# Grouped attention with three product buffers per engine and three resident groups, and an output projection that alternates its halves

### What is the reference?

```python
def _L1_attn_ref(x, w_qkvw, w_out):      # B, S, dim = x.shape; H, G = 16, 4
    qkvw = x @ w_qkvw
    chunks = jnp.split(qkvw, G, axis=-1)
    subs = [jnp.split(t, G, axis=-1) for t in chunks]
    q, k, v, w = (jnp.concatenate([subs[i][z] for i in range(4)], axis=0) for z in range(4))
    ...                                   # q, k, v, w in heads of HD = 4
    attn = jax.nn.softmax(q @ k.swapaxes(-2, -1) * HD ** (-0.5), axis=-1)
    o = (attn @ v).swapaxes(1, 2).reshape(B, S, dim)
    return o * w.reshape(B, S, dim) @ w_out

x = x + _L1_attn_ref(_layernorm(x, axis=-1), L1_attn_w_qkvw, L1_attn_w_out)
```

### Which lines change?

Each engine's products go into three buffers, taken in the order in which the engine writes them, over the whole run of groups and not restarted in each. The third pair of buffers lies in F, where the projections of three groups stay instead of four; the copy of a group's projections waits for the group three before it. The output projection is issued as one block after the second sums, with the two halves of 64 rows alternating.

```diff
+H4 = 3
+SLOTS4 = {RING_D: 3, RING_P: 3}
-        prodD, prodP = take(2, 2, 64, I4), take(2, 2, 64, I4)
+        prods = take(4, 2, 64, I4)
-        QK = F[:].rearrange("p two t s d -> p (two t s d)").rearrange("p (g z n) -> p g z n", g=G4, z=4)
+        F_flat = F[:].rearrange("p two t s d -> p (two t s d)")
+        QK = F_flat[:, 0:H4 * 4 * 4 * D].rearrange("p (g z n) -> p g z n", g=H4, z=4)
+        spare = F_flat[:, H4 * 4 * 4 * D:].rearrange("p (a i e j) -> p a i e j", a=2, i=2, j=I4)
+        prodD, prodP = ([prods[:, 2 * a], prods[:, 2 * a + 1], spare[:, a]] for a in range(2))
...
+        def order4(ring):
+
+            return [(kind, n if kind == "q" else n - 1, u) for n in range(GROUPS + 1) for kind, u in ring
+                    if (n < GROUPS if kind == "q" else n > 0)]
+
+        def slot4(ring, kind, n, u):
+
+            return order4(ring).index((kind, n, u)) % SLOTS4[ring]
+
+        def used4(ring, kind, n, u):
+
+
+            k = order4(ring).index((kind, n, u)) - SLOTS4[ring]
+            if k < 0:
+                return None
+            kind, n, u = order4(ring)[k]
+            return (s4_s, 8 * n + (u + 1)) if kind == "q" else (s4_o, 8 * n + (u + 1))
...
-            def out4(n, half):
+            def out4(n):
 
                 pe.wait_ge(s4_oT, n + 1)
-                lanes = slice(64 * half, 64 * half + 64)
                 for bb in range(2):
                     for r in range(4):
-                        mm = pe.matmul(bank[4 + half][:, bb * D:(bb + 1) * D],
-                                       oT4[lanes, r, bb].rearrange("p i r -> p (i r)"), wo4[lanes, r],
-                                       start=r == 0, stop=r == 3)
-                mm.then_inc(s4_y, 1)
+                        for half in range(2):
+                            lanes = slice(64 * half, 64 * half + 64)
+                            mm = pe.matmul(bank[4 + half][:, bb * D:(bb + 1) * D],
+                                           oT4[lanes, r, bb].rearrange("p i r -> p (i r)"), wo4[lanes, r],
+                                           start=r == 0, stop=r == 3)
+                            if bb == 1 and r == 3:
+                                mm.then_inc(s4_y, 1)
...
                 if W:
                     project4(n + 1, 1)
-                if C:
-                    out4(n - 2, 0)
                 if A:
                     sums4(n, 1)
+                if C:
+                    out4(n - 2)
                 if W:
                     project4(n + 1, 2)
-                if C:
-                    out4(n - 2, 1)
...
-                if at_least(m, G4):
-                    act.wait_ge(s4_ow, m - (G4 - 1))
+                if m >= H4:
+                    act.wait_ge(s4_ow, m - (H4 - 1))
```

More of the change, by code:

```diff
@@ L198, in build @@
         st4, mv4, rs4 = take(B, 6), take(B, 2), take(B, 2)
-        h4 = prodD.rearrange("p a b c d -> p (a b c d)").rearrange("p (s d) -> p s d", s=16)[:, 0:B]
+        h4 = prods[:, 0:2].rearrange("p a b c d -> p (a b c d)").rearrange("p (s d) -> p s d", s=16)[:, 0:B]
         XG = X[:].rearrange("p (q b h) g d -> p q b h g d", q=2, b=2)
-        QK = F[:].rearrange("p two t s d -> p (two t s d)").rearrange("p (g z n) -> p g z n", g=G4, z=4)
+        F_flat = F[:].rearrange("p two t s d -> p (two t s d)")
+        QK = F_flat[:, 0:H4 * 4 * 4 * D].rearrange("p (g z n) -> p g z n", g=H4, z=4)
+        spare = F_flat[:, H4 * 4 * 4 * D:].rearrange("p (a i e j) -> p a i e j", a=2, i=2, j=I4)
+        prodD, prodP = ([prods[:, 2 * a], prods[:, 2 * a + 1], spare[:, a]] for a in range(2))
         w4_raw = arena[:, ROT_AT:ROT_AT + 2 * 4 * D].rearrange("p (k n) -> p k n", k=KD)
@@ L254, in product4 @@
             if u in QK_D:
-                return prodD, RING_D.index(("q", u)) % 2, (s4_qD, 4 * n + (QK_D.index(u) + 1))
-            return prodP, RING_P.index(("q", u)) % 2, (s4_qP, 4 * n + (QK_P.index(u) + 1))
+                return prodD, slot4(RING_D, "q", n, u), (s4_qD, len(QK_D) * n + (QK_D.index(u) + 1))
+            return prodP, slot4(RING_P, "q", n, u), (s4_qP, len(QK_P) * n + (QK_P.index(u) + 1))
         def value4(n, u):
             if u in PV_D:
[L261 to L276, removed]
+                return prodD, slot4(RING_D, "v", n, u), (s4_vD, len(PV_D) * n + (PV_D.index(u) + 1))
+            return prodP, slot4(RING_P, "v", n, u), (s4_vP, len(PV_P) * n + (PV_P.index(u) + 1))
+        def order4(ring):
[9 more added lines that the diff above has]
+            return (s4_s, 8 * n + (u + 1)) if kind == "q" else (s4_o, 8 * n + (u + 1))
         def even_q4(n):
@@ L282, in products_qk @@
         def products_qk(eng, ring, prod, ready, n, A, V, u):
-            use = used4(ring, n, A, V, ring.index(("q", u)))
+            use = used4(ring, "q", n, u)
             if use is not None:
                 hold(eng, *use, held)
-            at, I, pos = ring.index(("q", u)) % 2, slice(2 * u, 2 * u + 2), n % G4
+            at, I, pos = slot4(ring, "q", n, u), slice(2 * u, 2 * u + 2), n % H4
             if ring is RING_D:
@@ L292, in products_qk @@
             ks = QK[:, pos, 1].rearrange("p (e j) -> p e j", j=I4)
-            eng.tensor_tensor(prod[:, at], qs.unsqueeze(3).broadcast_to([P, 2, 64, I4]),
+            eng.tensor_tensor(prod[at], qs.unsqueeze(3).broadcast_to([P, 2, 64, I4]),
                               ks.unsqueeze(1).broadcast_to([P, 2, 64, I4]), ALU.mult).then_inc(ready, 1)
         def products_pv(eng, ring, prod, ready, n, A, V, u):
-            use = used4(ring, n, A, V, ring.index(("v", u)))
+            use = used4(ring, "v", n - 1, u)
             if use is not None:
@@ L301, in products_pv @@
             hold(eng, s4_e, 8 * (n - 1) + (u + 1), held)
-            at, pos = ring.index(("v", u)) % 2, (n - 1) % G4
+            at, pos = slot4(ring, "v", n - 1, u), (n - 1) % H4
             ps = sc4[:, 2 * u:2 * u + 2].rearrange("p i c j -> p i (c j)")
             vs = QK[:, pos, 2].rearrange("p (d x) -> p d x", d=D4)
-            eng.tensor_tensor(prod[:, at].rearrange("p i (d c) j -> p i d (c j)", d=D4),
+            eng.tensor_tensor(prod[at].rearrange("p i (d c) j -> p i d (c j)", d=D4),
                               ps.unsqueeze(2).broadcast_to([P, 2, D4, C4 * I4]),
@@ L659, in sums4 @@
                     pe.wait_ge(s4_sub, 8 * n + (u - 1))
-                by_d = src[:, at].rearrange("p i (d c) j -> p d i (c j)", d=D4)
+                by_d = src[at].rearrange("p i (d c) j -> p d i (c j)", d=D4)
                 for d in range(D4):
@@ L935, in keep4 @@
                     act.copy(even_q4(m)[:, v // 2], src[:, :, 0])
-                act.copy(QK[:, m % G4].rearrange("p z (i e) -> p i z e", e=64)[:, 2 * v:2 * v + 2, 0:4:3], src[:, :, 0:4:3])
-                act.copy(QK[:, m % G4].rearrange("p z (e j) -> p j z e", j=I4)[:, 2 * v:2 * v + 2, 1:3],
+                act.copy(QK[:, m % H4].rearrange("p z (i e) -> p i z e", e=64)[:, 2 * v:2 * v + 2, 0:4:3], src[:, :, 0:4:3])
+                act.copy(QK[:, m % H4].rearrange("p z (e j) -> p j z e", j=I4)[:, 2 * v:2 * v + 2, 1:3],
                          src[:, :, 1:3]).then_inc(s4_wq, 1)
@@ L1302, in values4 @@
                 src, at, _ = value4(m, u)
-                dve.tensor_reduce(o4[:, (2 * u) % 8:(2 * u) % 8 + 2, u // 4], src[:, at], AX_X, ALU.add).then_inc(s4_o, 1)
+                dve.tensor_reduce(o4[:, (2 * u) % 8:(2 * u) % 8 + 2, u // 4], src[at], AX_X, ALU.add).then_inc(s4_o, 1)
             def total4(m, z):
@@ L1393, in s4 @@
                         dve.wait_ge(s4_ops, n - 1)
-                    dve.tensor_tensor(ow4, o4, QK[:, (n - 1) % G4, 3].rearrange("p (h a e) -> p a h e", h=2, e=64),
+                    dve.tensor_tensor(ow4, o4, QK[:, (n - 1) % H4, 3].rearrange("p (h a e) -> p a h e", h=2, e=64),
                                       ALU.mult).then_inc(s4_ow, 1)
```

### What does the profiler show before the change?

The page is one execution under the profiler, slowest core; times in us unless marked ns, Lnnn a source line. Parts: engine busy times, 40 slices in busy tenths (PEclk is TensorE's granted clock), DMA queues, the critical chain, the costliest instruction groups (busy, mean ns, idle before and its releaser), DMA issues.

```text
span 2688.6 us, 36435 instructions
## 1 busy us (share of the span) xinstructions
PE 2463.0 (92%) x11036; PEld 1502.7 (56%) x11036; DVE 1786.2 (66%) x3249; ACT 972.6 (36%) x2605; POOL 1614.4 (60%) x1411
## 2 busy tenths in 40 slices
PE   6888899999987999899999979998988888759998
PEld 3444466666654555466666645555555555436665
DVE  5888677777761333577777733335588888768886
ACT  2333255656551111456555631113222222112322
POOL 5666587777760112577777721114488877757774
PEclk9999999999997999999999989998999999869999
DMA  5000000000001000100000010010000000000000
GB/s 176 8 0 0 6 10 10 8 10 8 6 8 68 24 27 28 46 11 8 10 8 10 7 35 19 27 30 4 0 1 0 0 1 34 0 0 16 12 11 24
DMA packets 52350, 47.92 MB, mean 18 GB/s; under 512 B 4968, under 2 KB 49712, under 8 KB 51504
## 3 DMA queue, kind: packets, MB, share of 16 engines
q1 hardware_dynamic: 52272, 46.97, 5.6%
HBM read 23.64 MB, written 6.55 MB: 11 GB/s over the span
## 4 chain that ended last, share of the span: by engine, by line
PE 63%; POOL 14%; DVE 10%; issue 9%; DMA 1%; POOLq 1%; ACT 1%; SPq 0%; DVEq 0%; ACTq 0%
PE bank L517 12%; PE bank L590 10%; PE bank L662 7%; PE bank L600 6%; PE bank L510 5%; PE bank L490 5%; PE bank L500 5%; PE bank L560 4%; POOL arena L305 3%; POOL arena L1664 3%; DVE arena L1047 2%; PE bank L522 2%; PE bank L649 2%; PE bank L682 2%; DVE arena L1038 1%
## 5 line engine op out<-in xcount | busy, mean ns | idle before, releaser
L1558 POOL TENSOR_TENSOR arena<-arena 128x512 f32<-128x512 f32 x256 | 266.4, 1042 | 195.1 <-DVE arena L1114 195.1
L517 PE MATMUL bank<-arena 128*128 128x512 f32 x768 | 374.1, 612 | 5.1 <-DVE arena L1155 4.2
L590 PE MATMUL bank<-arena 128*128 128x512 f32 (+1 forms) x704 | 323.7, 605 | 1.0 <-DVE F L1137 1.0
L305 POOL TENSOR_TENSOR arena<-arena,F 128x2048 f32<-128x2048 f32 x56 | 257.8, 4612 | 96.6 <-PE bank L662 86.7
L662 PE MATMUL bank<-arena,ident 128*128 128x512 f32 x512 | 248.2, 630 | 53.8 <-DVE arena L1295 23.0
L840 ACT ACTIVATE arena<-arena 128x256 f32<-128x256 f32 x512 | 255.9, 502 | 88.0 <-DVE arena L1109 87.1
L1103 DVE TENSOR_TENSOR arena<-bank,arena 128x512 f32<-128x512 f32 x256 | 175.1, 684 | 129.1 <-PE bank L490 129.1
L1224 DVE SCALAR_TENSOR_TENSOR arena<-bank,arena 128x512 f32<-128x512 f32 x96 | 71.7, 748 | 255.1 <-ACT arena L904 255.1
L904 ACT ACTIVATE arena<-bank,arena 128x512 f32<-128x512 f32 x96 | 65.9, 687 | 431.8 <-PE bank L590 431.8
L590 PEld LDWEIGHTS bank<-arena 128*128 128x128 f32 (+1 forms) x704 | 134.2, 193 | 146.0 <-issue 139.6
L517 PEld LDWEIGHTS bank<-arena 128*128 128x128 f32 x768 | 138.7, 194 | 130.1 <-issue 125.4
(11 more groups left out here) (177 smaller groups left out, 5003.6 us busy)
## 6 DMA issues: line engine op xcount, KB each, us to landing
X<-in_x SPq DMA_DIRECT2D x8, 512.0 KB, 3.9
arena<-F SPq DMA_DIRECT2D x64, 64.0 KB
arena<-F SPq DMA_DIRECT2D x16, 256.0 KB
out<-X SPq DMA_DIRECT2D x8, 512.0 KB, 2.9
arena<-F SPq DMA_DIRECT2D x64, 63.5 KB
arena<-F SPq DMA_DIRECT2D x16, 254.0 KB
arena<-in_wqkv SPq DMA_DIRECT2D x2, 1536.0 KB, 7.2
arena<-in_w SPq DMA_DIRECT2D x2, 1386.0 KB, 10.0
```

Of the source, the lines that this page charges most:

```text
L305: eng.tensor_tensor(prod[:, at].rearrange("p i (d c) j -> p i d (c j)", d=D4), ps.unsqueeze(2).broadcast_to([P, 2, D4, C4 * I4]), vs.unsqu ...
L517: mm = pe.matmul(dst, s2_hT[:, k], wqkv[:, k, lo:lo + 512], start=k == 0, stop=k == KD - 1)
L590: mm = pe.matmul(bank[b + 2 * (j % 2)][0:n, :], w1[:, k, c:c + n], s3_hT[:, k], start=k == 0, stop=k == KD - 1)
L1558: pool.tensor_tensor(pr[:, p], pr[:, p], rsm[:, p].unsqueeze(2).broadcast_to([P, 2, 2 * P]), ALU.mult).then_inc(s2_nm, 1)
```

### How long did it take before?

| | |
|---|---|
| median of 3 runs | 2691.67 us (2689.44 to 2691.71) |
| profiled execution: time, span | 2690.41 us, 2688.6 us |
| busy over the span | PE 92%, DVE 66%, POOL 60%, ACT 36% |
| busy from 2080 to 2140 us (one group, windows view) | PE 53.96, DVE 51.17, POOL 49.34, ACT 15.56 us of 60 |
| granted TensorE clock, 2080 to 2140 and 2320 to 2380 us | 0.97 and 0.66 |
| first sums of successive groups start at (chain of waits) | 2045.43, 2102.93, 2158.75, 2216.26, 2273.75 us |
| last value product on POOL starts at (line view) | 2366.3 us |

### What did the forecast say?

The prediction took a loop of DVE, PE and POOL with little slack as the bound. Gains of 10 us in six full groups, 8 to 12 and 3 us at the end were summed to 22 to 24 us: 2668 us, range 2648 to 2684.

### What happened to the run time?

Run time went down by 0.65%.

The changed kernel takes 2673.22 us (median of 4 runs, 2671.30 to 2674.88) against 2690.56 us before: a ratio of 0.9935, 95% interval 0.9918 to 0.9953, or 17.3 us less.

A forecast was written before the change was run, and what follows sets the result against it.

The forecast's parts named there:

- POOL's waits go away: In each group, a third buffer removes POOL's two largest waits for PE's sums, 5.69 and 4.22 us.
- Three resident groups cost nothing: Keeping projections of three groups adds no time, since the transposes before the projections on PE already wait for the same gate.
- A full group gains some 1.5 to 2 us, 10 us over six: DVE saves 3.8 us of waiting for POOL per full group and pays about 2.5: 10 us over six groups.
- The addition comes about 2.5 us later: DVE's first addition, formerly before the second sums, comes after sums and both output projection halves, about 2.5 us later.
- The alternating halves overlap: Output projection: at 0.144 us an instruction both halves take some 4.4 us instead of 7.4, 3 us of PE's time per group.
- The end of the stage: Last two steps and last output projection: 8 to 12 us from POOL's early start, 3 us from the shorter projection.
- POOL's early start: In the last two steps, which have no projections, POOL leads and starting early gains 8 to 12 us.
- The shorter last output projection: At the end of the stage, the last output projection gets shorter and gains 3 us.
- The strongest way to the other side: Halves don't overlap, DVE's addition waits some 6 us, full groups grow 2 to 3 us: 2700 us; slower had chance 0.06.

### Why the prediction came out right, and where its steps were wrong

The prediction gave 2668 us, 2648 to 2684, and faster with a chance of 0.86; 2673.2 us were measured, 17.3 us less than before where it had 22 to 24 (its terms, 10, 8 to 12 and 3 us, add up to 21 to 25). The number is right in part by luck: the full groups gave nothing instead of 10 us, and the end of the stage gave 16.1 us instead of 11 to 15.

**The main cause of what was measured.** Of the 17.3 us, 16.1 come from the end of the stage: the step from 7 to 8 takes 44.2 us instead of 52.4, and from there to the end of the last output projection it takes 15.9 us instead of 23.8. The six full groups before took 341.8 us and take 342.6 us now. They gave nothing because POOL, with a third buffer, no longer stands idle where DVE makes the one value product of a group that is its own. That product reads both operands from SBUF. It took 2.28 us in the full groups before, now falls into POOL's run and takes 4.2 to 8.8 us: 39.0 us instead of 13.7 in the six groups. Two runs show that this is what the groups lost. With one operand of that product in PSUM (the right result of that unit left out) the kernel took 2645.7 us, and the six groups 317.1. With POOL held back until the product was done, all data where they were, it took 2647.3 us, and the six groups 317.4. In both the product took 2.28 us, and full groups fell from 54.8 or 59.4 us to about 53.

**POOL's waits go away: right for the waits that were named, not for POOL as a whole.** The prediction said that POOL's waits for the sums that read its buffers would go. They fell from 69.3 us to 8.7 between 1960 and 2330 us. All that POOL waited for there fell only from 69.6 to 60.3 us: it now waits 33.3 us for the projections of its next group and 18.3 for DVE. The prediction did not ask what POOL would run into where it no longer stood still. Before the change POOL was idle for 4.2 us just where DVE made its value product; the wait that looked like waste kept the two apart, but for the last 0.9 us of the product.

**Three resident groups cost nothing: right.** The copies of the projections, which ACT makes, have to wait for the group three before. In the list of waits from 1960 to 2330 us ACT waits for DVE's subtractions alone, 281.1 us against 280.1 before.

**"A full group gains some 1.5 to 2 us, 10 us over six": wrong.** This is the step that failed. It set DVE's 3.8 us of waiting for POOL against the later addition alone, put at about 2.5 us (which leaves 1.3, not 1.5 to 2), and took DVE's product at its old 2.28 us. Measured, the six groups took 0.8 us more than before, and their products 25.3 us more than at 2.28 us each. The Trainium skill, "SBUF — State Buffer", states in its section "Who interferes with whom" that a VectorE instruction with two SBUF inputs contends with a GpSimd instruction that reads SBUF. The Trainium skill states on the same page, in its section "Summary: rules for kernel authors", that of these two the second to issue blocks until the first finishes. The traces agree where one of the two waited for one instruction of the other: 2.59 us for DVE and 5.7 us for POOL where DVE was first, 4.2 to 4.3 us for DVE where POOL was, and no loss on either side with an operand in PSUM. In half of the full groups the traces show more than these rules: the engine that waits was passed over again, and 8.8 us is the rest of one POOL product, a second one, and its own 2.28 us.

**The addition comes about 2.5 us later: right in size.** DVE adds the first half of the output projection to x, and in the new order that half is ready only after the sums and both halves. DVE waits up to 3.0 us for it in a full group. The price shows only without the collision: moving the addition down to the second one took 21.2 us off the kernel with the PSUM operand. From the changed kernel it took only 7.1 us, and none of that from full groups, because DVE's product then took 12.5 to 12.6 us in four of the six.

**The alternating halves overlap: right, and better than forecast.** The prediction took 0.144 us an instruction from the scores of an earlier block, 4.4 us for both halves (32 times 0.144 is 4.6). They take 3.71 us, 0.116 us an instruction, half of the 0.233 of before. The Trainium skill, "TensorEngine Tiling (Array Packing)", section "Theoretical Speedup", gives up to twice the speed for a contraction of at most 64 rows; the trace agrees, with 7.30 to 3.71 us.

**The end of the stage: 8 to 12 us right, 3 us too small.** The step from 7 to 8, where POOL's early start was forecast to pay, gave 8.2 us. Most of that is the third buffer: with it alone this step was 6.1 us shorter than before, with the alternating projection alone 1.2 us. The shorter last output projection was put at 3 us, a little less than what it saves at full clock. It lies in a stretch of low granted clock: the old order took 12.48 us at 0.50, the new one takes 5.17 us, with a mean of 0.73 while it runs. With what is around it that was 7.9 us, and with the alternating projection alone 7.2 us. This miss of 5 us and the 1.3 us before the first group covered a good part of the 11 us missed in the full groups.

**The strongest way to the other side** (halves that don't overlap, so that the addition waits 6 us) did not come. The real danger was another: three buffers alone took 2652.7 us and the alternating projection alone 2666.0 us, 37.2 and 23.9 us less than before, and both together gain less than either. Alone, either order left DVE's product at 2.3 to 3.9 us in the full groups.

What stays open is which engine goes next when DVE's product waits and POOL's following one is ready. DVE's product started 1.52 us into POOL's in a group where it took 8.80 us, and 1.57 us into it in one where it took 4.27 us, so it is not the start alone. The traces of the changed kernel and of the one with the addition moved down show a pattern. POOL's second product of the scores, which runs or comes next when DVE's product begins, goes to the third buffer, in F, in every third step. In the six such steps among steps 1 to 7 of the two kernels DVE's product was never passed over; in the other eight it was in seven. That the buffer is the cause is not shown: one of the eight was let in (4.16 us).

### What carries over to other kernels?

Before an engine is freed from a wait, look at what the other engine does during that wait: two engines that were never busy at once may share a path. For DVE and POOL, list the DVE instructions with both operands in SBUF and see whether they fall into POOL's idle time; if they do, either keep such a gap by a wait that POOL can afford (4 us a group bought 25.9 us here) or read an operand from PSUM. The second bought 27.6 us here, but in a kernel that left out the right result of that unit, so what it costs to bring the right data there is not shown. Two changes that each gain should be timed apart as well as together, since an order that suits one can take away the gap that the other needs.

### What did the runs show of the hardware?

- A 128x2048 float32 product on DVE with both operands in SBUF took 2.28 us with POOL idle, 2.59 us when started just before POOL's product, 2.6 to 5.4 us when started inside one and let in after it (the rest of that one, and about 2.2 us), and 8.7 to 8.8 or 12.5 to 12.6 us when POOL's next product or next two went first. With one operand in PSUM it took 2.28 us throughout.
- POOL pays too: its product of the scores took 5.7 us instead of 3.7 when DVE's went first, its value product 6.6 instead of 4.5.
- Matmuls of 64x128 weights by 256 columns, in float32, took 0.228 us each one after the other on the same 64 rows, and 0.116 us each with the two sets of rows in turn and an own bank for each, both at a granted clock of 1.00.
